# Score tiles for the softmax maxima: one head by all keys in place of two heads by half the keys

**Trace summary.** How to read it: one execution, slowest core, us unless ns; L and a number is a source line. 1 busy time by engine, 2 the same in 40 slices (tenths; PEclk the granted TensorE clock), 3 DMA queues, 4 the chain that set the end, 5 groups by cost and what they waited for, 6 DMA issues and landing times.

```text
span 419.6 us, 6132 instructions; the slowest of 8 cores (413.1 to 419.6 us)
## 1 busy us (share of the span) xinstructions
PE 390.5 (93%) x2261; PEld 248.5 (59%) x2261; DVE 237.1 (57%) x330; ACT 216.7 (52%) x331; POOL 147.8 (35%) x119
## 2 busy tenths in 40 slices
PE   0998889999999999997898899999999999999996
PEld 0785544434445553665676564665368778778885
DVE  3847984785687662644838764754824445432121
ACT  8623135556565577562352335448966555444441
POOL 4204005707604704801010200014764766443432
PEclk9998999999999999999999956999999999999999
DMA  7288630000000004106045600001300210010001
GB/s 208 96 198 189 143 73 2 0 2 0 2 1 2 0 2 113 42 7 145 2 95 158 150 3 0 2 2 51 102 25 27 71 32 0 2 50 0 2 1 50
DMA packets 12285, 21.47 MB, mean 51 GB/s; under 512 B 2528, under 2 KB 2656, under 8 KB 12128
## 3 DMA queue, kind: packets, MB, share of 16 engines
q1 hardware_dynamic: 12000, 21.02, 19.7%
q10 hardware_dynamic: 256, 0.07, 0.1%
HBM read 7.38 MB, written 1.05 MB: 20 GB/s over the span
## 4 chain that ended last, share of the span: by engine, by line
PE 80%; DVE 9%; ACT 4%; issue 3%; DMA 1%; POOL 1%; ACTq 0%; SPq 0%; DVEq 0%
PE ps_slots L849 11%; PE ps_acc L695 11%; PE ps_slots L821 10%; PE ps_slots L638 7%; PE ps_slots L639 7%; PE ps_slots L640 7%; PE ps_acc L709 6%; DVE tops L1244 6%; PE ps_acc L638 4%; PE ps_acc L640 4%; PE ps_acc L639 4%; PE ps_slots L772 3%; PE ps_slots L914 2%; DMA x_in<-x_in_dram 1%; PE ps_slots L737 1%
## 5 line engine op out<-in xcount | busy, mean ns | idle before, releaser
L1244 DVE TENSOR_REDUCE tops<-ps_slots 128x2 bf16<-128x1024 f32 (+2 forms) x112 | 120.4, 1108 | 58.0 <-PE ps_slots L821 36.2
L1039 ACT ACTIVATE probs<-ps_slots 128x1024 f32<-128x1024 f32 (+3 forms) x70 | 62.5, 919 | 35.3 <-PE ps_slots L849 33.8
L821 PE MATMUL ps_slots<-stacks 96*128 96x512 f32 (+2 forms) x224 | 72.0, 416 | 7.7 <-DVE tops L1244 4.6
L849 PE MATMUL ps_slots<-stacks 97*128 97x512 f32 (+3 forms) x224 | 69.0, 404 | 1.6 <-DVE tops L1244 1.0
L629 POOL TENSOR_TENSOR psums<-psums,probs 128x2048 f32<-128x2048 f32 x9 | 41.3, 4585 | 62.2 <-ACT probs L1039 61.7
L821 PEld LDWEIGHTS ps_slots<-stacks 96*128 96x128 f32 x224 | 39.2, 200 | 34.9 <-issue 12.7
L617 POOL TENSOR_TENSOR w_lo<-nat,w_hi 128x512 fp32r<-128x512 f32 x32 | 41.3, 1290 | 48.7 <-ACT w_hi L1125 48.6
L849 PEld LDWEIGHTS ps_slots<-stacks 97*128 97x128 f32 x224 | 38.0, 194 | 32.0 <-issue 16.0
L1356 DVE SCALAR_TENSOR_TENSOR nat<-ps_slots,nat 128x512 f32<-128x512 f32 x32 | 22.1, 691 | 56.3 <-PE ps_slots L640 47.7
L1125 ACT CAST w_hi<-nat 128x512 fp32r<-128x512 f32 x32 | 19.9, 622 | 43.7 <-DVE nat L1356 43.7
L611 POOL TENSOR_SCALAR_AFFINE_SELECT probs<-probs 128x256 f32<-128x256 f32 x22 | 10.6, 491 | 76.7 <-ACT probs L1039 76.6
(11 more groups left out here) (153 smaller groups left out, 617.7 us busy)
## 6 DMA issues: line engine op xcount, KB each, us to landing
stacks<-nat SPq DMA_DIRECT2D x96, 128.0 KB, 2.4
x_in<-experts_dram SPq DMA_DIRECT2D x16, 256.0 KB, 2.7
x_in<-x_in_dram SPq DMA_DIRECT2D x4, 256.0 KB, 4.4
probs<-mats_dram SPq DMA_DIRECT2D x2, 512.0 KB, 7.1
probs<-mats_dram SPq DMA_DIRECT2D x1, 1024.0 KB, 10.0
out_dram<-res_norm SPq DMA_DIRECT2D x4, 256.0 KB, 2.1
stacks<-w_turn ACTq DMA_DIRECT2D x16, 4.0 KB
sel_w<-sel_dram SPq DMA_DIRECT2D x1, 32.0 KB, 6.0
```

The costliest lines, as they stand in the source:

```text
L821: mm = pe.matmul(acc[:, HALF * e:HALF * e + n_keys], q_st[0:MID, g, i // PH, j, P * (i % PH):P * (i % PH) + P], k_st[0:MID, g, kh, j, 0:n_ ...
L849: mm = pe.matmul(at[:, a:HALF], k_st[0:MID + 1, g, k // PH, j, P * (k % PH):P * (k % PH) + P], q_st[0:MID + 1, g, hf, j, a:HALF], start=Tr ...
L1039: done(act.activation(tile_of(s)[:, e:e + 2, a:HALF], acc[:, :, a:HALF], ACT.Exp, scale=SCALE), s)
L1244: done(dve.reduce_max(tops[:, kh, i // PH, 2 * pr:2 * pr + 2, i % PH], acc[:, :, 0:cols(st, i, kh)], AX_X), s)
```

**Timings so far.**

| what | value |
| --- | --- |
| time, median of 3 runs | 418.43 us (417.97 to 421.19) |
| profiled execution: time; span of its slowest core (core 1) | 421.31 us; 419.6 us |
| PE busy on core 1 | 390.5 us (93%), 2261 matmuls |
| DVE / ACT / POOL busy on core 1 | 237.1 / 216.7 / 147.8 us |
| chain that ended last | PE 80%, DVE 9%, ACT 4%, issue 3% |
| core 1 | span 419.6 us, mean granted clock 0.974 |
| core 2 | span 413.1 us, mean granted clock 0.995 |
| core 7 | span 417.4 us, mean granted clock 0.984 |
| core 1, 240 to 260 us | PE busy 19.63 us, granted clock 0.57 |
| core 2, 240 to 260 us | PE busy 19.02 us, granted clock 1.00 |
| core 7, 240 to 260 us | PE busy 18.98 us, granted clock 0.83 |

**Reference program.**

```python
# stage 0: group norm, 8-head attention over all 1024 positions, residual
qkv = qkv_w @ group_norm(x) + qkv_b
a = softmax(q.T @ k / sqrt(32)) @ v.T          # 8 heads of 32
x = x + proj_w @ a + proj_b
# stage 1: layer norm, causal 8-head attention, residual
t = x.T;  t = t + causal_attention(layer_norm(t))
# experts: layer norm, top 2 of 32 gates, 64 hidden units each
t = t + sum_e gate[e] * (relu(layer_norm(t) @ keys[e]) @ values[e])
```

**Modification.** In every unit but the first, and in stage 1 only for query tiles of the second half (i of 4 or more), a score tile holds one head by all its keys: two matmuls into the two banks with the same queries, one mask in stage 1, and one reduction to one column. These units have no peak step. The first unit keeps its tiles of two heads where i is under 4, and its peak steps. ORDER is another string, with 40 unused matmuls in place of 43; the last run of them, late in the expert steps, has 4 and not 8.

```diff
--- before.py
+++ after.py
@@ -30,14 +30,14 @@
 
 
 ORDER = (
-    "q3 w4 w4 w1 q9 w1 q3 t1 q1 t3 q2 t3 q1 w6 t4 q2 t2 q1 t1 q1 w4 t1 r1 t4 w3 r1 m1 t2 w6 t2 m1 t1 m1 t2 m1 t2 "
-    "m3 t1 m1 t1 m2 t1 m2 r1 t1 m1 t3 m1 t2 m2 r1 t2 n1 m1 t1 m1 t1 m1 t2 l1 m2 t1 m2 t2 m2 t1 m2 t1 m1 t1 m2 t1 "
-    "m1 t3 m1 r1 t2 l1 t1 r1 n1 m1 t1 m1 t1 m1 t1 l1 m2 t1 l1 m2 t1 m2 t1 l1 t2 l1 t2 m1 l1 r1 t1 m1 l1 t1 m1 t1 "
-    "m1 t1 m1 l1 m2 t2 m1 l1 r1 l1 n1 m1 l1 m1 q3 m7 t3 m1 t1 m1 t1 r1 t2 m3 t1 m1 l1 n1 r1 q1 m1 q1 l1 q1 m1 q2 "
-    "m1 l1 m1 l4 t3 w1 m1 l1 t1 m1 l1 t2 l1 t2 q2 m2 r2 w4 n1 q2 m2 q1 m1 t5 p1 t3 q1 t2 q1 l1 m1 r1 m2 t4 m1 t4 "
-    "m1 q1 t2 l1 r1 t1 m1 n1 t1 m1 t1 m1 t2 m2 t1 l1 m2 t2 l1 m2 t1 l1 t1 l1 r1 t2 m1 l1 m1 t1 l1 t1 m1 t1 m1 t1 "
-    "m1 r1 l1 m4 n1 p2 m1 l1 m2 p1 l1 p1 l1 m2 p2 m3 l2 w1 l1 m2 x1 m3 p1 x1 m1 p1 x1 n1 x1 l1 x4 l1 x3 p1 x1 l1 "
-    "p1 l1 x1 p2 l1 x1 l1 x1 p1 x4 l1 p1 x3 l1 p2 x2 l1 x2 w8 x1 l2 x39 "
+    "q3 w1 w4 w4 q13 t4 q1 t2 q1 t1 w6 q2 t4 q1 t1 q1 t2 w4 t1 r1 q1 t2 w6 t1 w3 r1 m1 t2 w3 t2 m1 t1 m1 t3 m2 t1 "
+    "m1 t1 m3 t1 m2 t1 m1 r1 t1 m1 t2 m1 t1 m2 r1 t2 m1 n1 t1 m1 t1 m1 t2 l1 m2 t1 m2 t1 m2 t1 m2 t1 m1 t1 m1 t2 "
+    "m2 t3 m1 l1 r1 t2 r1 n1 m1 t1 m2 t2 l1 m2 t1 l1 m1 t1 m3 t1 l1 t2 r1 l1 t1 m1 l1 t1 m1 l1 t1 m1 t2 m2 l1 m2 "
+    "t1 m1 l1 r1 l1 n1 m1 l1 m1 q2 m3 q1 m4 t4 m2 r1 t2 m2 t1 m1 t1 m1 l1 r1 n1 l1 m1 q4 l1 m1 q1 m1 l2 m1 l2 t3 "
+    "w1 m1 l1 t1 m1 l1 t2 l1 r1 m1 t2 q3 r1 m2 n1 q1 w4 m1 q1 t3 m1 t3 q1 t1 q1 t2 p1 l1 m1 r1 m1 q1 m1 t1 m1 t6 "
+    "m1 t1 l1 t1 r1 m1 n1 t2 m1 t1 m1 t3 l1 m3 t1 m1 l1 m1 t2 m1 l1 t1 l1 t1 m1 r1 l1 m1 t1 l1 t1 m1 t1 m2 r1 l1 "
+    "m4 n1 m1 p3 l1 m2 p1 l1 m1 p1 l1 p1 m4 l3 m2 x1 m3 p1 x1 m1 p1 x1 n1 x1 l1 x4 l1 x3 p1 x1 p1 l1 x1 l1 p3 x1 "
+    "p1 x1 l1 x1 l1 x3 l1 x3 l1 p2 x2 l1 x2 w4 x1 l2 x39 "
 )
 
 
@@ -87,7 +87,7 @@
         for pr in pairs:
             for i in tiles:
                 out += [("top", st, g, pr, i, kh) for kh in key_halves]
-            out += [("peak", st, g, pr, hf)] if len(key_halves) > 1 else []
+            out += [("peak", st, g, pr, hf)] if first_unit else []
         return early + [s for s in out if s not in early]
 
     def rows(self, st, g, hf):
@@ -146,6 +146,11 @@
 
     def all(self):
         return woven(self.streams(), ORDER)
+
+
+def wide(s):
+
+    return s[1:3] != (0, 0) and (s[1] == 0 or s[4] >= 4) or s[1:3] == (0, 0) and s[4] >= 4
 
 
 def added_up(s):
@@ -807,14 +812,27 @@
                     filled(mm, s)
                 elif kind == "top":
                     _, st, g, pr, i, kh = s
-                    heads = (2 * pr, 2 * pr + 1)
-                    for hf in sorted({i // PH, kh}):
+                    heads = (2 * pr + kh,) if wide(s) else (2 * pr, 2 * pr + 1)
+                    for hf in range(NH) if wide(s) else sorted({i // PH, kh}):
                         for j in heads:
                             if (st, g, hf, j) not in waited:
                                 waited.add((st, g, hf, j))
 
                                 pe.wait_ge(stacked[g][hf][j], STACK * (stacks_so_far(s, g, hf)))
                     acc = bank(s)
+                    if wide(s):
+                        j = 2 * pr + kh
+                        n_keys = HALF + cols(st, i, 1)
+                        for n in range(NH):
+                            mm = pe.matmul(acc[:, HALF * n:min(HALF * n + HALF, n_keys)],
+                                           q_st[0:MID, g, i // PH, j, P * (i % PH):P * (i % PH) + P],
+                                           k_st[0:MID, g, n, j, 0:cols(st, i, n)],
+                                           start=True, stop=(n == 0 or st == 0))
+                        if st:
+                            mm = pe.matmul(acc[:, n_keys - P:n_keys], ident_r[:], mask_qk_r[:],
+                                           start=False, stop=True)
+                        filled(mm, s)
+                        continue
                     n_keys = cols(st, i, kh)
                     diag = st == 1 and i // PH == kh
                     for e, j in enumerate(heads):
@@ -831,7 +849,9 @@
                         pe.wait_ge(peaked, no["peak"][("peak",) + s[1:]])
                     else:
                         for i in range(PH - 2, PH):
-                            read(("top", st, g, pr, PH * hf + i, 0))
+                            for kh in range(NH):
+                                if ("top", st, g, pr, PH * hf + i, kh) in no["top"]:
+                                    read(("top", st, g, pr, PH * hf + i, kh))
                     filled(pe.matmul(bank(s)[0:2 * PH, 0:P],
                                      tops[:, 0, hf, 2 * pr:2 * pr + 2, :].rearrange("p e i -> p (e i)"),
                                      minus_bf[:], start=True, stop=True), s)
@@ -1235,12 +1255,17 @@
                                                   op1=ALU.subtract), s)
                 elif kind == "top":
                     _, st, g, pr, i, kh = s
-                    acc = full(s).rearrange("p (e t) -> p e t", e=2)
+                    acc = full(s)
                     if i % PH == 0 and kh == 0:
 
                         row = rows_before(s, pr, i // PH)
                         if row > 0:
                             dve.wait_ge(row_ready, row)
+                    if wide(s):
+                        j = 2 * pr + kh
+                        done(dve.reduce_max(tops[:, 0, i // PH, j:j + 1, i % PH], acc[:, 0:HALF + cols(st, i, 1)], AX_X), s)
+                        continue
+                    acc = acc.rearrange("p (e t) -> p e t", e=2)
                     done(dve.reduce_max(tops[:, kh, i // PH, 2 * pr:2 * pr + 2, i % PH], acc[:, :, 0:cols(st, i, kh)], AX_X), s)
                 elif kind == "peak":
                     _, st, g, pr, hf = s
```

**Predicted.** TensorE was taken to bound the kernel, busy 390.5 of 419.6 us. Gains of 0.5 (combining), 0.3 (handoff) and at most 0.3 us (unused matmuls) summed to 1.1 us less, 417.3 us; 8 times in 10 between 412.5 and 421.

**Effect.** The edit hardly moved the run time (-0.48%).

| | before | after |
| --- | --- | --- |
| median time, 15 runs each, in turns | 418.43 us | 416.64 us |
| ratio after to before | | 0.9952, 95% interval 0.9929 to 0.9976 |
| profiled execution: time; span of its slowest core | 421.31; 419.6 us | 416.80; 414.9 us |
| lowest span of a core in it | 413.1 us | 409.8 us |
| PE busy on the slowest core | 390.5 us | 382.7 us |

The kernel is 0.5% faster: 2.0 us by the ratio (0.0048 x 418.4), 1.0 to 3.0 by its interval. Left out of ratios and counts throughout are runs in which a whole die ran slow or which took over 1.5% longer than the fastest of their kernel; of the kernel with the new tiles under the old order, three of these (424.7 to 425.6 us, its profiled one among them) were long by falls of the clock on single cores, so that the kernel is shown at its best.

The account below looks back on a forecast made before the run.

Parts of the forecast that it names:

- The combining steps, 0.5 us: Ten of twelve VectorE combining steps go, 242 ns each, 2.4 us; mostly hidden, so 0.5 us is gained at the end.
- their handoff, 0.3 us: Handoff from the combining steps to the row step goes; trace shows at most 1.3 us in four waits, 0.3 taken.
- TensorE's waits on the maxima: TensorE waits about 6 us on score-tile maxima: 4.6 before score matmuls, 1.0 before exponential ones; VectorE paces mainly 43 to 62 us.
- The tiles' reductions: VectorE's reductions keep count and elements: 2 x 512 pairs become 1 x 1024 (1222 ns each); 1222 + 688 becomes 2 x 954 ns.
- The order, 0 us but for its unused matmuls: First tiles need the keys' second half, second tiles no second head; 13 projection steps run ahead, so 0 taken.
- The unused matmuls, 0.3 us to the good: 40 warming matmuls for 43, four fewer near 356 us; gates' matmuls behind wait for VectorE anyway, so 0.3 us at most.
- The clock, left out of the sum: New order shifts where the clock falls, not summable; core 1 ran 20 us at 0.57; this makes the range.
- The strongest way to the other side: Heads' scores queue behind later key stacks near 45 us, TensorE idles before a low-clock stretch in every core: 422 us; no chance given.

**Why the prediction was right on the time and wrong on the reasons.**

The forecast was 1.1 us less, 417.3 us within 412.5 to 421, most likely within 1% of before. Measured were 416.64 us and a ratio of 0.9952 (0.9929 to 0.9976), 2.0 us less. The size held, but the sum behind it did not: none of its three terms (0.5 us of VectorE's time for the combining steps, 0.3 us for their handoff, 0.3 us for unused matmuls) is where the time came from, so that the number is in part luck.

- **Main cause.** The new order and the new tiles of stage 1 work only together. With the new order alone the kernel had a ratio of 1.0002, with the new tiles alone 1.0057, with both 0.9952, and with the order and the new tiles in stage 1 only 0.9946 (each good to 0.2 to 0.4%). The order shortens the run where attention passes from stage 0 to stage 1. An attention unit is one stage, one group of four heads and one half of the queries; taking each stretch between the ends of units from the core that was quickest in it, so that losses of the clock hardly count, the way from the end of the first unit to the end of the run went from 325.7 to 323.8 us. The order alone brings 1.1 us of this, the tiles on it 0.8. The tiles also keep the clock up on that schedule: 5% of the cores had a mean granted clock under 0.99 in the kernel after and none under 0.986; with the order alone these were 34% and 20%, before 31% and 8%. A long fall, to 1.2 GHz for more than 10 us behind 240 us, cost a core of the order-alone kernel 3.6 to 4.7 us in a stretch that takes 33.6, and the slowest core sets the time.
- **Shown by its reverse.** One more reduction of 824 ns on VectorE near 242 us, added to the kernel after, raised it to a ratio of 1.0013. The run with the clock's losses left aside grew by 0.5 us only, but 45% of the cores had a mean clock under 0.99. The other way round, three unused matmuls put into TensorE's wait near 241 us, with the new order and the old tiles, took that share from 34% to 11%, and the long falls from five of the eight profiled cores to none. Yet the ratio only went from 1.0002 to 0.9993, less than the intervals can tell: on five of these cores TensorE still waited 0.7 to 1.0 us near 220 us, and the schedule is 0.8 us longer than that of the kernel after.
- **The combining steps, 0.5 us, and their handoff, 0.3 us: wrong.** With the ten steps put back and waited for, the kernel took 416.29 us, ratio 0.9942, no slower than without them, and its schedule was 0.1 us longer. TensorE's waits on the maxima were read as a stock from which the saved VectorE time would be drawn. In sum they are no shorter after (6.4 us against 5.6) with 5 us less work on VectorE: what counts is where a single reduction falls, and the combining steps lay where VectorE had slack.
- **The tiles' reductions, no change because the elements are the same: right in sum, wrong in what follows.** For the tiles with the fewest keys 1222 + 424 ns became 824 + 824 ns, nearly the same total. It is the long one of the uneven pair for which TensorE waited 0.72 us until 242 us with the old tiles in the new order. An equal sum was taken for an equal schedule; this is the step that failed.
- **The order, 0 us but for its unused matmuls: wrong.** It is worth 1.1 us where no clock is lost. The stretch between the ends of the fourth and the fifth unit is 1.9 us shorter with it, with either tiles. TensorE's gaps were already visible before, 0.89 us ahead of the first mean of the layer norm and 0.92 us ahead of the first stage-1 projection, and the second string was not held against them; in the kernel after both are gone.
- **The unused matmuls, 0.3 us to the good: wrong.** With four of them gone TensorE waits 1.5 us ahead of the gates' matmuls, where it had waited 0.5 us, so nothing came of it. That the wait on VectorE sets the end there was right. The last stretch, from the end of the eighth unit, even went from 105.4 to 106.0 us with the new order and either tiles. The gates' matmuls come 0.5 us later after their logits, and this is one VectorE instruction between them, 0.23 us before and 0.78 after.
- **The clock, left out of the sum and kept for the range: right as a risk, too little as a reading.** The forecast saw that core 1 spent 20 us at a mean clock of 0.57 and ended 6.5 us after the fastest. It did not ask what the change does to TensorE's waits just ahead of that fall, and on this hangs whether the new order's gain is kept: with the old tiles it was lost. The strongest way to the other side, the clock falling behind late scores near 45 us, was the right kind with the wrong sign: between 35 and 60 us the clock fell on five of eight cores before, on one after and on none with the order alone. The trigger that the experiments showed lies near 240 us.

The traces have TensorE waiting a fraction of a microsecond here and there, 4.07 of 5 us busy on a core that kept its clock and 3.94 on one that lost it. The Trainium skill, "TensorE: Matmul & The Clock Gate", section "A second HAM failure mode: psum-queue depth-cycling", describes a kernel in which "the PE micro-idles between MM groups frequently enough that HAM oscillates" between half and full rate (HAM is its name for the monitor that gates TensorE's clock). By that section, short waits between groups of matmuls can be enough to lose the clock if they come often. The kernel with one more reduction, with its wait of 0.74 us and the fall to 0.50 behind it on four of eight cores, agrees; the other four had the same wait and kept the clock.

What stays open: why one core falls and its neighbour, with the same wait, does not; and how much of the 2.0 us is schedule and how much clock. Taking each stretch from its quickest core says 1.9 us for the schedule; the effect of the clock on the slowest of eight cores is a matter of counts. The mean span of the slowest core was 414.7 us after, and 417.5 and 416.9 us in two sets of runs of the kernel before, 2.8 and 2.2 us more, which leaves 0.3 to 0.9 us to the clock, but these means come from different sets of runs. Nor was it looked into why cores differ by up to 3.6 us at the end of the first unit, in both kernels, which goes into the slowest core's time as well.

**What to carry to other kernels.**

When VectorE frees the buffers that TensorE fills, look at the longest single step and at where it falls, not at its sum: splitting the same elements evenly can matter where taking work off does not. A schedule and a tile shape have to be measured together and apart, since either may lose alone what both bring. And ask of every small wait on TensorE whether a stretch of low clock stands behind it on some core; if so, the wait can cost several times its length, as here 0.8 us of added work cost 2.6 us.

**What was not expected of the hardware.**

- A wait of 0.74 us for one reduction, on a TensorE busy 3.94 of 5 us, was followed by some 10 us at 1.2 GHz on four of eight cores, and on the other four, with a wait as long (4.07 of 5 us busy on one), by no fall.
- One such fall left a mean clock of 0.983 to 0.988 on the cores of kernels with the new order, and cost 3.6 to 4.7 us in the stretch behind it. The mean alone does not tell one long fall from several short ones, which left 0.984 on a core of the kernel before.
- A reduction over 1024 elements of PSUM takes 1222 ns whether it gives one result per row or two.
- The same VectorE instruction on 128 x 128 elements took 0.23 us under the old order and 0.77 or 0.78 us under the new one, where it starts in the middle of a GpSimd instruction and ends with it. No run isolates the cause.
